# Head sums and small transposes on VectorE in place of TensorE's transposes, the 257th keys projected once a layer, and one dense expert part fewer

## The chip, the cores and the metric

The kernel runs on one core of a Trainium2 chip. Everything is float32. The metric is the device time of one execution in microseconds, as the median of several runs.

## The reference

Two layers, each of cross attention, causal self attention and a mixture of experts, all behind a layer norm and added to x. x has 64 sequences of 32 tokens of width 128; the context has 64 sequences of 257 rows of width 128. There are 16 heads of 8.

```python
for layer in (0, 1):
    h = layernorm(x)
    q = h @ Wq + bq;  k = ctx @ Wk + bk;  v = ctx @ Wv + bv          # 32 queries, 257 keys a sequence
    x = x + softmax(q k^T / sqrt(8) [layer 0: doubled, or -1e9 where masked]) v @ Wo + bo
    h = layernorm(x)
    s = q k^T / sqrt(8)        # 32 x 32, causal; layer 0 adds a term of normalised Pluecker lines
    x = x + softmax(causal(s)) v @ Wo + bo
    h = layernorm(x)
    x = x + sum over the 2 best of 8 experts of weight * expert(h)   # layer 0: silu-gated 256, layer 1: relu 512
```

In layer 1 the causal mask is `s * tril - 1e10 * (1 - tril)`.

## The kernel before

**Groups and streams.** The 64 sequences go in 16 groups of four (`GB`), so a group has 128 tokens, one a partition. A job is a layer and a group, 32 jobs in all. Three jobs are in flight, in three streams with buffers of their own. Job n belongs to stream n % 3.

**The order.** Each job is cut into steps, such as `("scores", n, b)`. A step has a part on one or more engines. `step_parts` gives each part an assumed duration, `all_tasks` gives what each part needs, and `list_schedule` lays all parts out in time with weights (`BONUS`, `WHEN`). What comes out is one fixed order for each of TensorE, VectorE, ScalarE, GpSimd and the DMA queue of SP, and the PSUM bank of each TensorE step. Each engine then goes through its order and waits on semaphores. A wait therefore holds everything behind it on that engine.

**Cross attention of a group.** `kproj` and `vproj` project 256 of the 257 context rows of each sequence (1024 columns). `kvtail` (L1109, L1110) projects the four 257th rows, and VectorE puts them into the key tile KT and into vt. `ln` makes mean and variance (VectorE) and the power -1/2 (GpSimd), `lnT` normalises on VectorE (L1437), transposes on TensorE and copies on ScalarE. `qproj` makes the queries, and GpSimd spreads them over four columns a head (L1000). `scores` (L1128) is a matmul of 32 rows for each of 16 sets of (sequence, quarter of the heads); `soft` is a maximum on VectorE and an exponential with its sum on ScalarE. `ptrans` transposes the probabilities (L1135) and ScalarE copies them to PT (L1314). `pv` (L1148) multiplies them with the values, two steps a group of 32 records each.

**What closes it.** The 257th probability is not in these products. `tailV` copies it out 32 times (GpSimd, L1044), transposes that (TensorE, L1158), scales it by vt (ScalarE, L1321) and adds pv's result (VectorE, L1471). `sel` takes the reciprocal of the sums and spreads it (GpSimd, L1007), `rT` transposes that (TensorE, L1165), and `norm` multiplies (VectorE, L1485, 128 x 512). The result On has four parts, one for each head of a quarter, of which all but the own one is zero; GpSimd adds the four in two operations (L1031, L1034). `oproj` (L1171) projects, and VectorE adds x (L1490).

**Self attention.** `qk`, `kself` and `vself` make queries, keys spread by ScalarE (L1335) and values (TensorE L1184, copied by L1347). Layer 0 has the lines: `lines` (four products and differences of 96 columns on VectorE, L1495 to L1500, and the sum of squares), `linesN` (a power, GpSimd), `linesU`, `linesT`, `jlines`. `sscore` (L1210) makes scores, adds the mask and takes the maximum (VectorE), subtracts (GpSimd) and exponentiates (ScalarE). `snorm` sums and inverts (VectorE L1462, L1464) and multiplies the 128 x 512 probabilities (GpSimd, L1038). `sptrans` transposes them (TensorE, L1216) and copies (ScalarE, L1360). `spv` (L1227) is 16 products of 32 x 32 tiles. `norm` is the same as above with a constant mask.

**Experts.** Groups form parts (`PARTS`): layer 0 has 8 + 8 groups, layer 1 8 + 5 sorted groups and three dense ones. In a sorted part, `sort` gives each token two rows, `scat` writes them by expert, and tiles of 128 rows follow: 2 x groups + 7 of them, each with `wload` (384 KB in layer 0, 578 KB in layer 1), `xload`, `tT`, `tup` (L1260), `tdown` (L1268), `ystore`. `gath` and `mix` bring the results back. A dense part is one group that goes through all 8 experts, 8 tiles, and needs no sort, scatter or gather.

The rows buffers must be zero ahead of the first scatter: SP's queue writes both (L896, `rows<-xg`) before it begins its order, behind the first loads.

Of the kernel before, what the change touches and what calls it, by code (L numbers as in the profile page):

```python
# [29 lines left out]
H, DH = 16, 8  # L30
GB = 4
# [13 lines left out]
NJ = 2 * NG  # L45

# [5 lines left out]
PARTS = ((0, 0, 8, False), (0, 8, 16, False), (1, 0, 8, False), (1, 8, 13, False), (1, 13, 14, True), (1, 14, 15, True), (1, 15, 16, True))  # L52
# [25 lines left out]
for _n, _w in (("ident", 128), ("head_q", 4), ("head_n", 4), ("quad", 4), ("causal0", 32),  # L78
               ("tril", 32), ("causal1", 32), ("jmat", 128), ("head_j", 4), ("half", 1), ("mhalf", 1), ("eps", 1),
               ("before", 128), ("ones", 128), ("upto8", 64), ("iota8", 16), ("steps", GMAX), ("turn", TMAX),  # L80
               ("pair0", 2), ("mid0", 2), ("pair1", 2), ("mid1", 2)):
    CONST[_n] = (_at, _at + _w)
    _at += _w
# [18 lines left out]
TILED = {"scores": 1, "pv": 2, "vself": 2, "spv": 3}  # L102
# [19 lines left out]
def step_parts(kind, n, m):  # L122
    l = layer_of(kind, n)
    return {
        "bo": ((PE, 4 * MM), (DVE, .65)), "mask": ((POOL, 3.69), (DVE, 1.35)) if n < STREAMS else ((POOL, .97), (DVE, .52)), "mload": ((SP, .4),), "mstore": ((SP, .4),),
        "kproj": ((PE, .9), (VACT, .575)), "vproj": ((PE, 4 * MM + .03), (VACT, .47)),
        "kvtail": ((PE, .365), (DVE, .25)), "ln": ((DVE, .54), (POOL, .79)), "xpb": ((POOL, .43),),
        "lnT": ((DVE, .32), (PE, TR + .02), (VACT, .16)), "qproj": ((PE, MM + .03), (VACT, .26)),
        "bq": ((POOL, 1.01),), "scores": ((PE, .56),), "soft": ((DVE, .41 - .075 * l), (VACT, .5 - .04 * l)),
        "ptrans": ((PE, 4 * TR + .03), (VACT, .47)), "pv": ((PE, .935),),  # L130
        "tailV": ((POOL, .58), (PE, 4 * TR + .02), (VACT, 1.04), (DVE, .61)),
        "sel": ((DVE, .17), (POOL, 1.02)), "rT": ((PE, 4 * TR + .02),), "norm": ((DVE, .6), (POOL, 1.32)),
        "oproj": ((PE, MM + .05), (DVE, .21)), "qk": ((PE, 2 * MM + .02), (VACT, .26), (POOL, 1.03)), "kself": ((VACT, 1.37),),
        "vself": ((PE, .37), (VACT, .17)), "lines": ((PE, 3 * MM), (VACT, .38), (DVE, 1.3)),
        "linesN": ((POOL, 2.88),), "linesU": ((DVE, .22),),
        "linesT": ((PE, TR + .02), (VACT, .16), (POOL, 1.03)), "jlines": ((PE, MM + .02), (VACT, 1.04)),
        "sscore": ((PE, 4 * MM * (2 - l) + .03), (DVE, 1.27 + .66 * l), (POOL, 1.05), (VACT, .53)),
        "snorm": ((DVE, .89), (POOL, 1.05)), "sptrans": ((PE, 4 * TR + .03), (VACT, .47)), "spv": ((PE, .92),),
        "route": ((PE, .16), (DVE, (.8 if l and is_dense(n) else 1.2) + .2 * l), (VACT, .2)), "gates": ((DVE, .75),),
        "sort": ((PE, .8), (DVE, 3.7)), "scat": ((POOL, 1.2),), "gath": ((POOL, 1.25),), "mix": ((DVE, 1.37),),  # L140
        "wload": ((SP, 2.4 if l else 1.6),), "xload": ((SP, .45),), "ystore": ((SP, .4),), "xstore": ((SP, .4),),
# [9 lines left out]
FREED = {"bo": DVE, "kproj": VACT, "vproj": VACT, "kvtail": DVE, "lnT": VACT, "qproj": VACT, "ptrans": VACT,  # L151
         "tailV": VACT, "oproj": DVE, "vself": VACT, "lines": VACT, "linesT": VACT, "jlines": VACT, "sscore": DVE,
         "sptrans": VACT, "route": DVE, "sort": DVE, "tT": VACT, "tdown": DVE}
FILLS = tuple(FREED) + ("scores", "rT", "qk", "tup")
FIRST = {("kproj", PE): (5.8, 9.5, 13.0), ("ln", DVE): (5.8, 9.5, 13.0), ("xpb", POOL): (5.8, 9.5, 13.0),
         ("mask", POOL): (9.5, 13.0, 20.0), ("bo", PE): (18.0,)}
BEGIN = 4.0
SP_BEGIN = 32.0
# [7 lines left out]
def all_tasks():  # L166
# [19 lines left out]
    def attention(n):  # L186
        (l, g), p = JOBS[n], n - STREAMS
        x_from = [("mix", NUMBER[0, g], 0, DVE)] if l else []
        again = p >= 0
        if n == 0:  # L190
            add("bo", 0, 0)
        if again:
            add("ctx", n, 0, ("kproj", p, 1, VACT), ("vproj", p, 1, VACT), ("kvtail", p, 0, DVE))
# [14 lines left out]
        add("kvtail", n, 0, ("kproj", n, 1, PE))  # L208
        add("ln", n, 0, *x_from, *([("lnT", p, 2, DVE)] if again else []))
        add("lnT", n, 0, ("ln", n, 0, POOL), dve=[("lnT", p, 2, VACT)] if again else [],  # L210
# [365 lines left out]
def perceiver(nc, x_d, ctx_d, mask_d, wsq_d, blob0_d, blob1_d, const_d, bcol_d, brow_d, rows_d, made_d, bias_d, out_d):  # L576
# [10 lines left out]
    with ExitStack() as ctx:  # L587
# [167 lines left out]
        def at(i, n, k):  # L755

            return i * n + k
# [994 lines left out]
```

## Time and profile before

| | us |
|---|---|
| median of 3 runs | 951.41 |
| lowest, highest | 950.03, 956.71 |
| the profiled execution: span | 952.7 |

The profile is one execution. Busy time of an engine is the time in which at least one of its instructions ran. A float32 matmul shows as two records on PE (x16 is 8 matmuls), a transpose as one. Durations of neighbouring matmuls overlap, so the time that a step takes of TensorE is read from its start to the start of the next.

### The profile page before, as it was taken

The page shows a single profiled execution, that of the slowest core. Times are in us where ns is not written, and L with a number is a line of the kernel's source. Part 1 is how long each engine was busy: PE and PEld are TensorE (multiplying, and loading weights), DVE is VectorE, ACT ScalarE, POOL GpSimd, SP SyncE. Part 2 cuts the span into 40 slices and gives each one's busy share as a digit, 9 for nine tenths or more (in the row PEclk, how much of TensorE's full clock was granted, in tenths as well). Part 3 has the DMA queues.
Part 4 walks back from the last instruction along what each step waited for, and adds up shares of the span by engine and source line. Part 5 has one row for each costly group of instructions (what it writes and reads, how often), then busy time and mean ns, then how long its engine had stood idle before and what let it go on. Part 6 is the DMA issues. An engine that isn't in the chain of part 4 may idle for free.

```text
span 952.7 us, 28854 instructions
## 1 busy us (share of the span) xinstructions
PE 858.1 (90%) x9934; PEld 694.0 (73%) x9934; DVE 689.3 (72%) x2333; ACT 708.2 (74%) x2309; POOL 566.5 (59%) x755
## 2 busy tenths in 40 slices
PE   6986999999888898998988899988889999999997
PEld 4665676667666777776766788766666888888887
DVE  3856777777777757877785677888785866755785
ACT  4975889899888657687889577888889785676422
POOL 5567666666688534587668623676578444653540
PEclk9999899999999999999999999999999999999999
DMA  8744111111142463231022176120041355788786
GB/s 242 232 118 124 40 46 46 47 48 50 48 141 68 115 183 110 79 90 38 24 69 98 43 230 177 49 74 27 24 167 36 108 153 160 239 239 250 217 285 188
DMA packets 73230, 112.46 MB, mean 118 GB/s; under 512 B 9024, under 2 KB 52672, under 8 KB 72960
## 3 DMA queue, kind: packets, MB, share of 16 engines
q1 hardware_dynamic: 69376, 103.01, 36.6%
q0 software_dynamic: 3712, 7.61, 2.8%
q8 instruction: 83, 1.36, 0.6%
q14 instruction: 59, 0.48, 0.2%
HBM read 95.36 MB, written 15.22 MB: 116 GB/s over the span
## 4 chain that ended last, share of the span: by engine, by line
PE 48%; DVE 14%; POOL 13%; ACT 11%; issue 7%; DMA 5%; SPq 1%; POOLq 0%; DVEq 0%; ACTq 0%
PE bank L1260 8%; PE bank L1268 7%; PE bank L1135 5%; PE bank L1128 4%; PE bank L1148 4%; PE bank L1210 4%; ACT P L1303 3%; POOL rows L1052 3%; PE bank L1102 3%; PE bank L1095 2%; PE bank L1227 2%; ACT P L1306 2%; ACT PT L1314 2%; POOL lrn L1014 2%; POOL rstd L978 1%
## 5 line engine op out<-in xcount | busy, mean ns | idle before, releaser
L1314 ACT COPY PT<-bank 128x512 f32<-128x512 f32 x256 | 155.8, 615 | 15.3 <-PE bank L1135 14.0
L1135 PE MATMUL bank<-cst,P 128*128 128x128 f32 x1024 | 154.2, 280 | 9.6 <-ACT P L1306 3.5
L1303 ACT ACTIVATE P<-P,nmax 128x257 f32<-128x257 f32 x256 | 133.1, 523 | 25.3 <-DVE nmax L1449 25.3
L1306 ACT ACTIVATE P<-bank,nmax 128x257 f32<-128x257 f32 x256 | 128.4, 511 | 28.0 <-DVE nmax L1453 27.6
L1135 PEld LDWEIGHTS bank<-cst,P 128*128 128x128 f32 x1024 | 115.9, 143 | 42.7 <-issue 21.4
L1449 DVE CUSTOM_DVE_ANT_0 P<-bank,maskb 128x257 f32<-128x257 f32 x256 | 111.4, 476 | 7.8 <-PE bank L1128 7.3
L1128 PE MATMUL bank<-KT,spread 32*128 32x257 f32 x1024 | 92.7, 432 | 22.9 <-ACT P L1306 5.2
L1453 DVE TENSOR_REDUCE nmax<-bank 128x1 f32<-128x257 f32 x256 | 96.0, 413 | 14.0 <-PE bank L1128 13.8
L1268 PE MATMUL bank<-blob,hT 128*128 128x128 f32 x696 | 96.9, 281 | 5.1 <-DVE hT L1627 3.0
L1260 PE MATMUL bank<-xgT,blob 128*128 128x128 f32 x688 | 90.6, 278 | 5.0 <-issue 4.0
L1268 PEld LDWEIGHTS bank<-blob,hT 128*128 128x128 f32 x696 | 85.4, 192 | 12.4 <-issue 9.2
L1000 POOL TENSOR_TENSOR spread<-qs,cst 128x512 f32<-128x512 f32 x64 | 67.0, 1047 | 39.3 <-ACT qs L1327 27.2
L1260 PEld LDWEIGHTS bank<-xgT,blob 128*128 128x128 f32 x688 | 82.6, 192 | 8.7 <-issue 7.3
L1031 POOL TENSOR_TENSOR On<-On 128x256 f32<-128x256 f32 x64 | 46.8, 732 | 67.3 <-DVE On L1485 66.8
L1095 PE MATMUL bank<-ctxT,wsq 128*128 128x512 f32 x128 | 67.7, 626 | 12.2 <-DMA ctxT<-ctx_in 7.4
L1062 POOL DMA_INDIRECT yb<-made,row x58 | 57.4, 990 | 32.9 <-issue 13.0
L1128 PEld LDWEIGHTS bank<-KT,spread 32*128 32x128 f32 x1024 | 42.3, 185 | 46.0 <-issue 31.4
L1052 POOL DMA_INDIRECT rows<-xnall,row x58 | 59.0, 1018 | 19.1 <-issue 16.1
L1148 PE MATMUL bank<-PT,V 128*32 128x128 f32 x2048 | 69.9, 278 | 0.4 <-ACT PT L1314 0.3
L1102 PE MATMUL bank<-wsq,ctxT 128*128 128x128 f32 x512 | 66.8, 279 | 0.3 <-ACT xgT L1369 0.2
L1380 ACT ACTIVATE hT<-bank,blob 128x128 f32<-128x128 f32 x128 | 36.9, 382 | 37.4 <-PE bank L1260 37.0
L1102 PEld LDWEIGHTS bank<-wsq,ctxT 128*128 128x128 f32 x512 | 61.0, 192 | 2.8 <-issue 1.8
(155 smaller groups left out, 2108.3 us busy)
## 6 DMA issues: line engine op xcount, KB each, us to landing
blob<-blob_in SPq DMA_DIRECT2D x64, 578.0 KB, 4.8
blob<-blob_in SPq DMA_DIRECT2D x46, 384.0 KB, 3.7
ctxT<-ctx_in SPq DMA_DIRECT2D x32, 514.0 KB, 3.7
maskb<-bias SPq DMA_DIRECT2D x52, 129.0 KB, 2.8
xg<-rows SPq DMA_DIRECT2D x86, 64.0 KB
made<-yt SPq DMA_DIRECT2D x86, 64.0 KB, 3.3
rows<-xg SPq DMA_DIRECT2D x2, 1472.0 KB, 13.7
bias<-hT SPq DMA_DIRECT2D x13, 129.0 KB, 2.6
```

Source lines behind the costliest of these rows:

```text
L1052: pool.indirect_dma_start(out=rows_d[p % 2], out_offset=bass.IndirectOffsetOnAxis(ap=row[p][:, k:k + 1], axis=0), in_=xnall[:, g, :], in_o ...
L1102: ins = nc.tensor.matmul(ps[:, k * 128:k * 128 + 128], ctxT[s][:, a:a + 128], w(f"v{l}"), start=True, stop=True)
L1128: nc.tensor.matmul(bank[bank_of[step, g]][:, 0:SK], BQ[s][rows, m, :, :], KT[s][rows, m, :], start=True, stop=True, tile_position=(32 * g, ...
L1135: ins = nc.tensor.transpose(ps[:, k * 128:k * 128 + 128], P[s][:, 2 * m + k // 2, (k % 2) * 128:(k % 2) * 128 + 128], ident)
L1148: ins = nc.tensor.matmul(ps[32 * g:32 * g + 32, 128 * b:128 * b + 128], V[s][:, 2 * b + k, 32 * g:32 * g + 32], PT[:, place_of[n, b][0], ( ...
L1260: ins = nc.tensor.matmul(ps[:, k * 128:k * 128 + 128], blob[q % NW][:, k * 128:k * 128 + 128], tokens, start=True, stop=True)
L1268: ins = nc.tensor.matmul(ps[:, 0:128], hT[:, q % NH, k * 128:k * 128 + 128], blob[q % NW][:, 512 + 128 * k:640 + 128 * k], start=(k == 0), ...
L1303: nc.scalar.activation(P[s][:, m, :], P[s][:, m, :], ACT.Exp, bias=nmax[s][:, m:m + 1], scale=-1.0, accum_out=sums[s][:, m:m + 1]).then_in ...
L1306: nc.scalar.activation(P[s][:, m, :], ps[:, 0:SK], ACT.Exp, bias=nmax[s][:, m:m + 1], accum_out=sums[s][:, m:m + 1]).then_inc(exp_done[s], 1)
L1314: nc.scalar.copy(PT[:, where, m % 2 * 512:m % 2 * 512 + 512], ps[:, :]).then_inc(pt_done[s], 1)
L1449: nc.vector.tensor_tensor_reduce(P[s][:, m, :], ps[:, 0:SK], mbias[s][:, b, :], mscale[s][:, b:b + 1], LOWEST, ALU.add, ALU.min, nmax[s][: ...
L1453: nc.vector.tensor_reduce(nmax[s][:, m:m + 1], ps[:, 0:SK], X, ALU.max, negate=True).then_inc(max_done[s], 1)
```

## The change

Seven things change, and the weights of the order with them.

1. Heads are stored in another sequence (`vo` permutes the columns of the value weights and the rows of the output weights). Head j of quarter g now lies in block j of the value columns, at place g, so that a product has a column block for each quarter g and a column of the mask `head_j` picks the partitions of that quarter. `pv` reads PT with a stride (`PTH`).
2. `tailV` and `rT` are gone. `sel` makes the reciprocal, a block transpose of the 257th probabilities and one of the reciprocals, both 128 x 128 on VectorE; GpSimd multiplies the first with the values of the tails.
3. `norm` is on VectorE alone: four operations of 128 x 128 that add the four masked parts, then a multiply by the transposed reciprocals.
4. In self attention the probabilities are transposed by VectorE (128 x 512) without division; `spv` is four full 128 x 128 products with a block-diagonal value tile VB, which ScalarE fills by four copies; `norm` divides.
5. The 64 tails are projected once a layer (`tails`); GpSimd copies the column of a group into KT (`ktail`).
6. The normalisation `lnT` and the lines' products move from VectorE to GpSimd, and the causal mask of layer 1 is one minimum.
7. Layer 1 has parts of 8 + 6 sorted groups and two dense ones. The zero fill is in four pieces inside SP's order.

```diff
-PARTS = (..., (1, 0, 8, False), (1, 8, 13, False), (1, 13, 14, True), (1, 14, 15, True), (1, 15, 16, True))
+PARTS = (..., (1, 0, 8, False), (1, 8, 14, False), (1, 14, 15, True), (1, 15, 16, True))
...
+                elif kind == "lnT":
+                    pool.wait_ge(rstd_step[s], at(i, 6, 2 * m + 2))
+                    if m == 0:
+                        wait(pool, xnT_done[s], i * 3 - 1)
+                    nc.gpsimd.tensor_scalar(xnall[:, g, :] if m == 2 else xn[s][:, :], xall[:, g, :], mv[s][:, 0:1], rstd[s][:, 0:1],
+                                            ALU.subtract, ALU.mult).then_inc(xn_done[s], 1)
+                elif kind == "ktail":
+                    pool.wait_ge(tails_done, 2 * l + 2)
+                    wait(pool, max_done[s], i * U)
+                    nc.gpsimd.tensor_copy(KT[s][:, :, KM], ktail[:, l, GB * g:GB * g + GB]).then_inc(ktail_done[s], 1)
...
+                    nc.gpsimd.tensor_tensor(tailp[s], weight[s], vtail[:, l, GB * g:GB * g + GB].unsqueeze(2).broadcast_to((128, GB, S)),
+                                            ALU.mult).then_inc(tail_done[s], 1)
...
+                    nc.tensor.matmul(ps[:, 0:NG * GB], w(f"k{l}"), ctx_tail[:, :], start=True, stop=True)
+                    nc.tensor.matmul(ps[:, NG * GB:2 * NG * GB], w(f"v{l}"), ctx_tail[:, :], start=True,
...
                                                        V[s][:, 2 * b + k, 32 * g:32 * g + 32],
-                                                       PT[:, place_of[n, b][0], (2 * g + k) * 128:(2 * g + k) * 128 + 128],
+                                                       PTH[:, place_of[n, b][0], :, k, g, :],
...
                     for b in range(GB):
-                        for g in range(NGR):
-                            rows = slice(32 * g, 32 * g + 32)
-                            ins = nc.tensor.matmul(ps[rows, 128 * b:128 * b + 128], VS[s][rows, b, :],
-                                                   sS[s][rows, 4 * b:4 * b + 4, :], start=True, stop=True,
-                                                   tile_position=(32 * g, 32 * g))
+                        ins = nc.tensor.matmul(ps[:, 128 * b:128 * b + 128], VB[s][:, b, :], sS[s][:, 4 * b:4 * b + 4, :],
+                                               start=True, stop=True)
...
+                    for j in range(J):
+                        rows = slice(32 * j, 32 * j + 32)
+                        ins = nc.scalar.copy(VB[s][rows, :, rows], ps[rows, 0:128].rearrange("p (b f) -> p b f", b=GB))
...
+                    nc.vector.transpose(weight[s], P[s][:, :, KM].unsqueeze(2).broadcast_to((128, U, DH))).then_inc(sel_step[s], 1)
+                    dve.wait_ge(sel_step[s], at(i, 3, 1))
+                    nc.vector.transpose(inverse[s], rsum[s][:, :].unsqueeze(2).broadcast_to((128, U, DH))).then_inc(sel_step[s], 1)
+                elif kind == "sptrans":
+                    dve.wait_ge(self_act[s], at(i, 1, 1))
+                    nc.vector.transpose(sS[s][:, :, :], sP[s][:, :, :]).then_inc(selfT_done[s], 1)
...
+                    if m == 0:
+                        nc.vector.scalar_tensor_tensor(On[s], products[:, :, 0, :], own[:, 0:1], tailp[s], ALU.mult,
+                                                       ALU.add).then_inc(on_done[s], 1)
+                    else:
+                        nc.vector.tensor_scalar(On[s], products[:, :, 0, :], own[:, 0:1], None, ALU.mult).then_inc(on_done[s], 1)
+                    for g in range(1, NGR):
+                        dve.wait_ge(on_done[s], k + g)
+                        nc.vector.scalar_tensor_tensor(On[s], products[:, :, g, :], own[:, g:g + 1], On[s], ALU.mult,
+                                                       ALU.add).then_inc(on_done[s], 1)
...
+                    nc.vector.tensor_tensor(On[s], On[s], inverse[s], ALU.mult).then_inc(on_done[s], 1)
...
-            for k in range(2):
-                sp.dma_start(rows_d[k].rearrange("(t p) d -> p t d", p=128),
-                             xg[:, 0, :].unsqueeze(1).broadcast_to((128, TMAX, 128))).then_inc(rows_clear, 16)
+                elif kind == "zero":
+                    a, b = [TMAX * (m // 2 + k) // (NZ // 2) for k in range(2)]
+                    sp.dma_start(rows_d[m % 2][128 * a:128 * b, :].rearrange("(t p) d -> p t d", p=128),
+                                 xg[:, 0, :].unsqueeze(1).broadcast_to((128, b - a, 128))).then_inc(rows_clear, 16)
...
+    vo = np.arange(D).reshape(NGR, J, DH).transpose(1, 0, 2).reshape(-1)
```

## Rows read from the trace of the kernel before

**Rows 1.** the page, part 1: busy us (share of the span) and instructions by engine.

```profile
PE 858.1 (90%) x9934; PEld 694.0 (73%) x9934; DVE 689.3 (72%) x2333; ACT 708.2 (74%) x2309; POOL 566.5 (59%) x755
```

**Rows 2.** span and mean granted TensorE clock of the core.

```profile
core 0: 952.7 us, clock 0.987
```

**Rows 3.** busy by stage: span, us, PE, PEld, DVE, ACT, POOL, clock, DMA share, GB/s.

```profile
50.00:100.00 50.00, 38.13 (x402) 29.16 (x402) 29.50 (x101) 32.53 (x97) 35.19 (x40) 0.91 0.44 119
100.00:250.00 150.00, 137.54 (x1705) 103.95 (x1701) 115.07 (x437) 135.26 (x434) 96.95 (x127) 1.00 0.17 47
...
600.00:720.00 120.00, 106.42 (x1355) 80.38 (x1348) 94.82 (x280) 100.78 (x326) 81.85 (x117) 1.00 0.22 69
...
830.00:950.00 120.00, 112.49 (x1144) 103.66 (x1140) 79.32 (x273) 57.12 (x195) 44.14 (x56) 1.00 0.78 240
```

**Rows 4.** the chain that ended last: start us, us, what.

```profile
136.68 1.96 PE bank L1210 x16
...
252.54 2.02 PE bank L1210 x16
```

**Rows 5.** TensorE in order of time, 200 to 225 us: start us, us, instructions.

```profile
204.00 0.34 PE L1109 MATMUL bank<-ctxT,wsq 128*128 128x4 f32 x2
...
204.43 0.47 PE L1199 MATMUL bank<-P,jscaled 128*128 128x128 f32 x2
...
208.19 0.60 PE L1158 MATMUL bank<-cst,tails 128*128 128x128 f32 x4
208.63 0.60 PE L1165 MATMUL bank<-cst,spread 128*128 128x128 f32 x4
...
215.93 1.08 PE L1227 MATMUL bank<-P 32*32 32x128 f32 x32 [0.28 <-issue]
216.94 0.72 PE L1128 MATMUL bank<-KT,spread 32*128 32x257 f32 x8
```

**Rows 6.** TensorE in order of time, expert tiles near the end.

```profile
936.06 1.06 PE L1260 MATMUL bank<-xnT,blob 128*128 128x128 f32 x8
936.96 1.06 PE L1268 MATMUL bank<-blob,hT 128*128 128x128 f32 x8
937.85 1.06 PE L1260 MATMUL bank<-xnT,blob 128*128 128x128 f32 x8
```

**Rows 7.** groups of instructions: busy us, mean ns of one, idle before.

```profile
L1321 ACT ACTIVATE On<-bank,vt 128x128 f32<-128x128 f32 x128 | 37.2, 391 | 13.0 <-PE bank L1158 12.7
...
L1360 ACT COPY P<-bank 128x512 f32<-128x512 f32 x32 | 18.9, 592 | 8.4 <-PE bank L1216 8.2
...
L1490 DVE TENSOR_TENSOR xall<-bank,xpb 128x128 f32<-128x128 f32 x64 | 18.3, 286 | 14.2 <-PE bank L1171 13.8
...
L1462 DVE TENSOR_REDUCE sums<-P 128x16 f32<-128x512 f32 x32 | 21.7, 677 | 4.0 <-ACT P L1357 3.9
...
L1485 DVE TENSOR_TENSOR On<-bank,cst 128x512 f32<-128x512 f32 x32 | 22.0, 688 | 13.2 <-PE bank L1227 12.8
...
L1437 DVE TENSOR_SCALAR xn<-xall,mv,rstd 128x128 f32<-128x128 f32 x64 | 26.2, 411 | 8.7 <-POOL rstd L978 6.9 <-ACT xnT L1294 0.9 <-issue 0.3
...
L992 POOL TENSOR_TENSOR xpb<-xall,bo 128x128 f32<-128x128 f32 x64 | 29.3, 460 | 16.8 <-DVE xall L1490 16.5
```

**Rows 8.** ScalarE in order of time, at 221 us.

```profile
220.92 0.27 ACT L1347 COPY P<-bank 128x128 f32<-128x128 f32 x1
221.07 1.54 ACT L1335 ACTIVATE P<-bank,kbias,cst 128x128 f32<-128x128 f32 x4
```

**Rows 9.** VectorE and GpSimd in order of time, at 221 us.

```profile
220.83 0.98 DVE L1498 TENSOR_TENSOR P<-P 128x96 f32<-128x96 f32 x1
...
220.63 1.07 POOL L1000 TENSOR_TENSOR spread<-qs,cst 128x512 f32<-128x512 f32 x1 [1.52 <-ACT qs L1327]
```

**Rows 10.** the page, part 6: DMA issues, count, KB each, us to landing.

```profile
rows<-xg SPq DMA_DIRECT2D x2, 1472.0 KB, 13.7
```

**Rows 11.** TensorE in order of time, at 98 us.

```profile
98.20 1.93 PE L1227 MATMUL bank<-P 32*32 32x128 f32 x32
```

More of the change, by code:

```diff
@@ L101 @@
 MM, TR = 0.227, 0.1125
-TILED = {"scores": 1, "pv": 2, "vself": 2, "spv": 3}
+TILED = {"scores": 1, "pv": 2, "vself": 2}
 SWITCH = 0.1
@@ L150 @@
 BANKS = {"scores": NGR, "pv": 1, "spv": 1}
[L151 to L156, printed above, removed]
+FREED = {"bo": DVE, "kproj": VACT, "vproj": VACT, "tails": DVE, "lnT": VACT, "qproj": VACT, "ptrans": VACT,
+         "oproj": DVE, "vself": VACT, "lines": VACT, "linesT": VACT, "jlines": VACT, "sscore": DVE,
+         "route": DVE, "sort": DVE, "tT": VACT, "tdown": DVE}
+FILLS = tuple(FREED) + ("scores", "qk", "tup")
+FIRST = {("kproj", PE): (5.8, 10.5, 17.0), ("ln", DVE): (5.8, 10.5, 17.0), ("xpb", POOL): (5.8, 10.5, 17.0),
+         ("mask", POOL): (10.1, 15.0, 23.5), ("bo", PE): (20.0,), ("tails", PE): (5.0,)}
 BEGIN = 4.0
-SP_BEGIN = 32.0
+SP_BEGIN = 22.0
 def banks_of(kind, n, m):
@@ L189, in attention @@
         again = p >= 0
+        if g == 0:
+            add("tails", n, 0, *([("tails", 0, 0, PE), ("bo", 0, 0, PE)] if l else []))
         if n == 0:
             add("bo", 0, 0)
+            for k in range(NZ):
+                add("zero", 0, k)
         if again:
-            add("ctx", n, 0, ("kproj", p, 1, VACT), ("vproj", p, 1, VACT), ("kvtail", p, 0, DVE))
+            add("ctx", n, 0, ("kproj", p, 1, VACT), ("vproj", p, 1, VACT))
         ctx = [("ctx", n, 0, SP)] if again else []
@@ L207, in attention @@
             add("vproj", n, m, ("kproj", n, 1, PE), *([("pv", p, PAIRS - 1, PE)] if again else []))
-        add("kvtail", n, 0, ("kproj", n, 1, PE))
-        add("ln", n, 0, *x_from, *([("lnT", p, 2, DVE)] if again else []))
-        add("lnT", n, 0, ("ln", n, 0, POOL), dve=[("lnT", p, 2, VACT)] if again else [],
+        add("ktail", n, 0, ("tails", NUMBER[l, 0], 0, DVE), *([("soft", p, U - 1, DVE)] if again else []))
+        add("ln", n, 0, *x_from, *([("lnT", p, 2, POOL)] if again else []))
+        add("lnT", n, 0, ("ln", n, 0, POOL), pool=[("lnT", p, 2, VACT)] if again else [],
             pe=[("route", p, 0, PE)] if again else [])
@@ L214, in attention @@
         for b in range(GB):
-            add("scores", n, b, *([] if b else [("bq", n, 0, POOL), ("kproj", n, 1, VACT), ("kvtail", n, 0, DVE)]))
+            add("scores", n, b, *([] if b else [("bq", n, 0, POOL), ("kproj", n, 1, VACT), ("ktail", n, 0, POOL)]))
             for u in range(NGR * b, NGR * b + NGR):
@@ L222, in attention @@
                 add("pv", n, b // 2, ("ptrans", n, 2 * b + 1, VACT), *([] if b > 1 else [("vproj", n, 1, VACT)]))
[L223 to L226 removed]
+        add("sel", n, 0, ("soft", n, U - 1, VACT), ("bo", 0, 0, DVE), pool=[("tails", NUMBER[l, 0], 0, DVE)])
         for m in range(2):
@@ L256, in experts @@
                 for m in range(2):
-                    add("scat", n, m, ("sort", p, 0, DVE))
+                    add("scat", n, m, ("sort", p, 0, DVE), ("zero", 0, NZ - 1, SP))
         else:
```

388 lines of the change are left out of this document (152 added, 236 removed).

## The prediction

> **What bounds the kernel now.** I read four views in this order. First the page's busy line and the mean clock of the core [rows 1, 2]: TensorE is busy 858.1 us of 952.7, ScalarE 708.2, VectorE 689.3, GpSimd 566.5, and TensorE ran at a mean 0.987 of full clock. Then the busy time by stage [rows 3], because the average hides two kinds of stretch. From 100 to 250 us only attention of layer 0 runs: TensorE 137.54 of 150 (92%), ScalarE 135.26 (90%), VectorE 115.07 (77%). From 600 to 720 us, attention of layer 1, it is 89, 84 and 79%. Where expert tiles run, as from 830 to 950, TensorE is at 94% and ScalarE at 48%. Third the chain that ended last [rows 4]: in the attention stretch the same step (the self scores of a group) comes back at 136.68 and, five groups later, at 252.54, so one group costs 23.17 us. In that period TensorE works 0.917 x 23.17 = 21.2 us, ScalarE 0.902 x 23.17 = 20.9, VectorE 0.767 x 23.17 = 17.8, GpSimd 0.646 x 23.17 = 15.0. So TensorE is the bound, everywhere, but in the pure attention of layer 0 ScalarE stands right behind it. Last the matmuls in order of time, for what a step takes of TensorE from its start to the start of the next.
>
> **TensorE per group.** The transposes of the 257th probabilities (tailV) start at 208.19 and the next step at 208.63: 0.44 us. The transposes of the softmax weights (rT) are the same four instructions, 0.44; those of the self probabilities (sptrans) again, 0.44 [rows 5]. The tail projection (kvtail) holds TensorE from 204.00 to 204.43, 0.43 us, although it has only 4 columns. All four leave. The self products (spv) take 1.01 us now, 215.93 to 216.94, as 32 records of small tiles; they become four full 128x128x128 products. Four such products are an up or a half of a down step of an expert tile: 936.06 to 936.96 and 936.96 to 937.85, 0.90 us [rows 6]. Sum: 3 x 0.44 + 0.43 + 0.11 = 1.86 us a group, 59.5 us over 32 groups. The two projections of all tails that come instead cost under 1 us in all: 58.5.
>
> **ScalarE per group.** Out go the four scaled copies of tailV (391 ns each, 37.2 us in 32 groups, so 1.16 a group) and the 512-wide copy of sptrans (18.9 / 32 = 0.59) [rows 7]. In come four copies of 32 partitions in place of one of 128. The present one takes 0.27 us but starts only 0.15 before the next instruction [rows 8]. Four cost 0.6 if they overlap so and 1.1 if not; I take 0.7, nearer to the start-to-start distance, so +0.55. Net 1.16 + 0.59 - 0.55 = 1.2 less: 20.9 becomes 19.7 (19.6 to 20.1).
>
> **VectorE per group.** Out: three normalisations (lnT) of 0.41, the 512-wide add of tailV and both 512-wide multiplies of norm at 0.69 [rows 7], in layer 0 the four 96-wide products of the lines, one of which took 0.98 [rows 9], in layer 1 a 512-wide mask step: at least 1.23 + 2.07 + 0.98 = 4.3. In: norm becomes four 128-wide operations on PSUM and one multiply, twice a group. A 128-wide one with a PSUM source is 0.286, a 512-wide one 0.69 [rows 7]: splitting one wide operation in four costs 1.14 instead of 0.69. So 2 x (4 x 0.286 + 0.35) = 3.0. Block transposes occur nowhere in the trace; the nearest rows are the same widths of other operations, 0.286 for 128 (three of them) and 0.68 for 512 (one) [rows 7]. I take these, 1.54, and as upper bound twice that, 3.1; a lower bound is half. Net about +0.2 to +0.3, with the bounds -0.5 to +1.8: VectorE goes from 17.8 to about 18.
>
> One more cost sits on the final multiply, which reads two tiles in SBUF. At 220.83 such an operation of VectorE took 0.98 us where 128 elements usually take 0.29 [rows 7], and ended within 0.2 us of a GpSimd operation that had started at 220.63 and took 1.07 [rows 9]: it was held. With GpSimd busy 65% of the time and about half of a 1 us operation left, that is 0.3 us a time, 0.6 a group, VectorE at 18.7 us. The Trainium skill (SBUF — State Buffer, section Who interferes with whom) states this as a rule: a VectorE instruction with two SBUF inputs and a GpSimd instruction that reads SBUF exclude each other for the whole instruction. By that rule the trace agrees, and the change takes as many such pairs away (the lines' products) as it adds.
>
> **GpSimd and the queues.** GpSimd loses 512-wide operations of about 1.07 (the selection, the softmax division) and the two sums of norm, and gets 128-wide ones of 0.46 [rows 7, 9]: three normalisations, the tail product, four 96-wide line products, the copy of a key column. About 5 us leave and 4 come; 15.0 becomes 14, no bound. The new wait for the previous scores of the stream before the key column (ktail) stands in GpSimd's order: behind it wait the query spreading and normalisations of the other two streams, and the first score matmul waits for it. Its work is done a whole period earlier as a rule, so nothing; if it came last each time, 0.3 us a group. The normalisation moved to GpSimd stands right behind the power that it needs, so VectorE's queue loses a wait that its soft steps stood behind. The five operations of norm are one place in VectorE's order; the soft steps of the other streams, and ScalarE's exponentials behind them, wait for its 1.5 us.
>
> **Expert tiles of layer 1.** Group 13 goes from a dense part (8 tiles) to the sorted one (17 tiles become 19): 64 tiles become 58. One costs 0.90 + 0.89 us of TensorE [rows 6]. Six are 10.7 us, less two transposes of tokens, 0.3: 10.4. By bytes it is six loads of 578 KB less, 3.5 MB, at the 240 GB/s of the last stretch [rows 3] up to 14. The last sort, scatter and gather now wait for one group more, and 16 dense tiles (29 us of TensorE) instead of 24 cover them; I take that as enough for its 12 gathers and count nothing.
>
> **Start.** Both zero fills of 1472 KB (13.7 us each to land [rows 10]) are cut in four and leave the head of SP's queue for a place in its order; mask staging begins earlier. From 50 to 100 us TensorE is busy only 38.13 us at clock 0.91 [rows 3]. A third of those 12 idle us might come back, or the pieces might delay context loads as much. I take 0, with -4 to +3.
>
> **The sum.** In layer 0 the period should go by what both engines shed. If TensorE sets it: 21.2 - 1.86 = 19.3 us of work at the same 91.7%, 21.1, 2.0 less. If ScalarE does: 23.17 x 19.7 / 20.9 = 21.8, 1.3 less. The middle, 1.6, on 16 groups is 26. In layer 1 ScalarE has more room: 1.86 on 16 groups is 30. With 10 for the tiles that is 66. The profiled execution is 952.7 us and the median of the runs 951.4, so nothing to convert: 952.7 - 66 = **887 us**.
>
> **Rivals.** (1) ScalarE and VectorE set the pace in all attention: 1.1 us a group in place of 1.7, because four partition-sliced copies don't pipeline (20.1 on ScalarE) and VectorE's five-step norms stand before the soft steps. 35 + 10 = 45, so 907. For it: ScalarE's 90% now. Against: the chain has far more TensorE than ScalarE pieces. (2) Everything goes with TensorE and the shorter chains (no transposes and copies between the softmax and the projection, no change of engine inside norm) fill idle time as well: 2.0 x 32 + 12 + 4 = 80, so 872. (3) A moving operand in four runs of 32 instead of one of 128: the pv products now read PT with a stride, and no matmul of the trace does. Nothing if only elements count; if it doubled the two pv steps of a group (each 32 records like spv, 1.0 us), 2 x 32 = 64 us come back: 951, no change. (4) The other side, slower: the clock. With lighter work TensorE has more gaps, and after gaps it ran at the lower level, 1.2 instead of 2.4 GHz: the first such matmuls of a self product took 1.93 us where 1.08 is usual [rows 5, 11]. That is 0.85 us lost for each us of work. To turn 66 us of gain into 10 of loss, 76 / 0.85 = 89 us of work must run so, about 170 us of the span, a mean clock below some 0.91, against 0.987 now [rows 2]. The rows show lower clock only beside waits of mask loading and between stages, so this is unlikely. (5) The order of steps is planned anew with other weights; a worse one could cost some per cent, and the trace can't say: 915 to 945.
>
> **How the numbers follow.** Forecast as summed (876 to 898): 0.50. ScalarE/VectorE-bound, to 915: 0.20. TensorE all through, 865 to 876: 0.15. Strided operand: 0.04. Clock: 0.03. Poor order: 0.08. The range takes the first three and part of the last: 866 to 920. Within 1%, about what a measurement of this kernel tells from nothing, I put most of the strided case and a little of the poor order, 0.06; slower 0.04; faster 0.90.
>
> **What would show it.** TensorE busy about 790 us; no transposes at the three lines; four spv matmuls in 0.9 us; the period of a group in layer 0 at 21 to 22 us; ScalarE near 670, VectorE 680 to 720, GpSimd near 500 us; 58 loads of 578 KB; block transposes near 0.29 and 0.68 us; pv steps still 1.0 us. Wrong would be a period above 22.5, ScalarE or VectorE over 93% in a stretch where TensorE is below 88%, pv at 2 us, or a mean clock below 0.95.

## The result, and the profile after

The changed kernel takes 946.7 us (median of 20 runs, 941.9 to 953.3) where the kernel before takes 951.1 (20 runs, 947.6 to 957.2). The ratio is 0.9951, with a 95% interval of 0.9933 to 0.9969: about half a per cent faster, 4.7 us instead of the 66 forecast. 887 was wrong, and 947 lies outside the range.

The work did go where the forecast said. The page's busy line after, then the chain that ended last as shares by engine:

```profile
PE 821.4 (87%) x8568; PEld 648.7 (69%) x8568; DVE 681.4 (72%) x2425; ACT 683.9 (72%) x2235; POOL 526.3 (56%) x762
...
PE 27%; DVE 20%; POOL 19%; ACT 14%; issue 12%; DMA 6%; SPq 1%; POOLq 0%; DVEq 0%; ACTq 0%
```

Against [rows 1], TensorE has 36.7 us less to do, ScalarE 24, VectorE 8, GpSimd 40, but the span is only 8 us shorter: TensorE stands idle 123 us instead of 95. In the chain no engine has more than 27%. In the kernel before it was:

```profile
PE 48%; DVE 14%; POOL 13%; ACT 11%; issue 7%; DMA 5%; SPq 1%; POOLq 0%; DVEq 0%; ACTq 0%
```

This share goes with the time only loosely: of the kernels below, e7, which is 31 us faster, has 26% for TensorE, and e6, as slow as this one, 44%. The clock, in the line of the core:

```profile
core 0: 944.6 us, clock 0.960
```

It was 0.987 [rows 2]. The same stages as in [rows 3]:

```profile
50.00:100.00 50.00, 36.76 (x344) 27.39 (x342) 35.47 (x133) 30.58 (x94) 36.95 (x48) 0.90 0.41 118
100.00:250.00 150.00, 128.77 (x1369) 94.52 (x1371) 101.41 (x396) 121.61 (x390) 86.15 (x131) 0.91 0.15 44
...
600.00:720.00 120.00, 105.22 (x1183) 79.28 (x1181) 93.30 (x305) 99.21 (x322) 74.43 (x110) 0.97 0.23 74
830.00:940.00 110.00, 101.36 (x1001) 94.30 (x998) 71.42 (x253) 48.06 (x171) 47.56 (x57) 1.00 0.85 266
```

From 100 to 250 us every engine has become less busy, TensorE 86% for 92, ScalarE 81 for 90, VectorE 68 for 77, GpSimd 57 for 65. A new bound would show as one engine that became busier; here all wait more. The self scores of a group, in TensorE's order of time (start, us, instructions), show the pace:

```profile
112.38 0.46 PE L1185 MATMUL bank<-P,spread 128*128 128x128 f32 x2
...
257.05 0.41 PE L1185 MATMUL bank<-P,spread 128*128 128x128 f32 x2
```

Between these two lie six groups, the third to the ninth: 144.67 / 6 = 24.1 us each, where the kernel before had 23.17 [rows 4] and the forecast wanted 21 to 22. That holds for this stretch. From the third to the sixteenth group, with the first expert tiles of layer 0 in between, the self scores lie 349.9 us apart and 352.3 in the kernel before. Now the groups of instructions that the change brought or touched (busy us, mean ns of one, idle before; of the scalar_tensor_tensor line 192 of its 224):

```profile
L1447 DVE SCALAR_TENSOR_TENSOR heads<-bank,cst,heads 128x128 f32<-128x128 f32 x192 | 67.4, 351 | 6.8
...
L1454 DVE TENSOR_TENSOR heads<-heads 128x128 f32<-128x128 f32 x64 | 21.6, 337 | 6.7
...
L1420 DVE STREAM_TRANSPOSE P<-P 128x512 f32<-128x512 f32 x32 | 22.1, 690 | 5.6 <-ACT P L1318 5.6
L1428 DVE STREAM_TRANSPOSE heads<-rsum 128x128 f32<-128x128 f32 x32 | 10.0, 312 | 1.1
L1414 DVE STREAM_TRANSPOSE heads<-P 128x128 f32<-128x128 f32 x32 | 8.1, 253 | 0.0
...
L1307 ACT COPY VB<-bank 32x128 f32<-32x128 f32 x128 | 32.6, 255 | 5.1 <-PE bank L1159 3.7
...
L973 POOL TENSOR_SCALAR xn<-xall,mv,rstd 128x128 f32<-128x128 f32 x64 | 51.4, 804 | 3.3
L992 POOL TENSOR_TENSOR xpb<-xall,bo 128x128 f32<-128x128 f32 x64 | 29.1, 458 | 83.9 <-DVE xall L1458 83.3 <-DVE bo L1359 0.4
...
L1138 PE MATMUL bank<-PT,V 128*32 128x128 f32 x2048 | 70.3, 279 | 1.5 <-ACT PT L1280 1.2
L1194 PE MATMUL bank<-P,VB 128*128 128x128 f32 x256 | 37.6, 293 | 4.3 <-issue 2.7 <-ACT PT L1280 0.7 <-ACT P L1272 0.7
```

Three of them are dearer than both my terms and what `step_parts` plans for them. **norm**: five dependent operations, 4 x 0.39 from start to start and 0.29 behind them, 1.86 us on the mean of its start-to-next distances (planned 1.30, forecast 1.50), 64 times. **lnT on GpSimd**: 0.80 (planned 0.45, forecast 0.46), 96 times. **vself on ScalarE**: four copies one behind the other, 1.05 (planned 0.55, forecast 0.7), 32 times:

```profile
204.26 1.05 ACT L1307 COPY VB<-bank 32x128 f32<-32x128 f32 x4
205.33 0.37 ACT L1283 ACTIVATE qs<-bank,bcol 128x128 f32<-128x128 f32 x1
```

What that does in the fixed order is seen in the chain of work that ended last, from 158 us on:

```profile
158.36 1.12 PE bank L1138 x32
159.51 0.36 DVE heads L1441
...
160.28 0.36 DVE heads L1447
160.67 0.36 DVE heads L1447
161.33 0.30 DVE st L1389
162.19 0.56 POOL rstd L966
162.75 0.42 POOL xpb L992
163.40 0.55 POOL rstd L966
164.05 1.59 POOL xn L973 x2
165.78 0.30 PE bank L1104
```

From the end of the products (159.48) to the transposition that TensorE does next in this chain (165.78) it is 6.3 us, all of it on VectorE and GpSimd. The links belong to several groups: VectorE's sums of one group (L1441, L1447) stand in its order ahead of the statistics of another (L1389), and GpSimd, which gets two groups' variances one after the other, has two powers, a residual sum and two normalisations of 0.8 us to do. TensorE goes on meanwhile with what its order holds, until it meets a step that isn't ready. Its waits for the changed steps, and the longest one of GpSimd (us in total, times, longest):

```profile
POOL xpb L992 <- DVE xall L1458: 83.3, 23, 9.2
...
PE bank L1146 <- DVE heads L1454: 16.2, 29, 1.8
PE bank L1104 <- POOL xn L973: 11.3, 24, 1.2
```

Of what TensorE's matmuls wait for, these two stand first: the end of norm and the output of lnT, the two steps that the change made long.

### The profile page after: what moved, and what is told of

The parts are those of the page before. It is cut to its first block, busy times and chain, and to the rows that moved or that the text cites. A ratio compares the mean times of both kernels' runs of the same rounds, so it can differ in the third digit from the quotient of the medians.

```text
span 944.6 us, 26105 instructions
## 1 busy us (share of the span) xinstructions
PE 821.4 (87%) x8568; PEld 648.7 (69%) x8568; DVE 681.4 (72%) x2425; ACT 683.9 (72%) x2235; POOL 526.3 (56%) x762
## 4 chain that ended last, share of the span: by engine, by line
PE 27%; DVE 20%; POOL 19%; ACT 14%; issue 12%; DMA 6%; SPq 1%; POOLq 0%; DVEq 0%; ACTq 0%
POOL rows L1044 5%; DVE heads L1447 4%; PE bank L1226 4%; ACT P L1269 4%; PE bank L1125 4%; PE bank L1234 4%; PE bank L1118 3%; PE bank L1185 3%; ACT PT L1280 2%; POOL lrn L1024 2%; POOL rstd L966 2%; ACT P L1272 2%; PE bank L1138 2%; POOL xn L973 2%; DMA yb<-made,row 2%
## 5 line engine op out<-in xcount | busy, mean ns | idle before, releaser
L1125 PE MATMUL bank<-cst,P 128*128 128x128 f32 x1024 | 163.5, 288 | 13.6 <-ACT P L1269 6.9
L1280 ACT COPY PT<-bank 128x512 f32<-128x512 f32 x256 | 151.1, 597 | 19.8 <-PE bank L1125 17.9
L1125 PEld LDWEIGHTS bank<-cst,P 128*128 128x128 f32 x1024 | 120.6, 148 | 48.4 <-issue 25.1
L1272 ACT ACTIVATE P<-bank,nmax 128x257 f32<-128x257 f32 x256 | 124.5, 493 | 36.5 <-DVE nmax L1406 35.5
L1118 PE MATMUL bank<-KT,spread 32*128 32x257 f32 x1024 | 97.0, 448 | 33.3 <-ACT P L1272 5.9
L1234 PE MATMUL bank<-blob,hT 128*128 128x128 f32 x648 | 91.7, 281 | 3.5 <-DVE hT L1582 2.3
L1234 PEld LDWEIGHTS bank<-blob,hT 128*128 128x128 f32 x648 | 79.8, 191 | 11.3 <-issue 7.6
L992 POOL TENSOR_TENSOR xpb<-xall,bo 128x128 f32<-128x128 f32 x64 | 29.1, 458 | 83.9 <-DVE xall L1458 83.3
L1447 DVE SCALAR_TENSOR_TENSOR heads<-bank,cst,heads 128x128 f32<-128x128 f32 x192 | 67.4, 351 | 6.8
L1094 PEld LDWEIGHTS bank<-wsq,ctxT 128*128 128x128 f32 x512 | 63.6, 196 | 7.5 <-issue 6.4
```

Source lines behind the costliest of these rows:

```text
L1094: ins = nc.tensor.matmul(ps[:, k * 128:k * 128 + 128], ctxT[s][:, a:a + 128], w(f"v{l}"), start=True, stop=True)
L1118: nc.tensor.matmul(bank[bank_of[step, g]][:, 0:SK], BQ[s][rows, m, :, :], KT[s][rows, m, :], start=True, stop=True, tile_position=(32 * g, ...
L1125: ins = nc.tensor.transpose(ps[:, k * 128:k * 128 + 128], P[s][:, 2 * m + k // 2, (k % 2) * 128:(k % 2) * 128 + 128], ident)
L1234: ins = nc.tensor.matmul(ps[:, 0:128], hT[:, q % NH, k * 128:k * 128 + 128], blob[q % NW][:, 512 + 128 * k:640 + 128 * k], start=(k == 0), ...
L1272: nc.scalar.activation(P[s][:, m, :], ps[:, 0:SK], ACT.Exp, bias=nmax[s][:, m:m + 1], accum_out=sums[s][:, m:m + 1]).then_inc(exp_done[s], 1)
L1280: nc.scalar.copy(PT[:, where, m % 2 * 512:m % 2 * 512 + 512], ps[:, :]).then_inc(pt_done[s], 1)
```

## The experiments

Unless the order is named as the edit, every engine keeps the order of the changed kernel. For the expectations I laid the planner's steps out in time once more, each engine's order kept and each step beginning when its engine, its inputs and its bank are free. This is the replay. With the planner's own durations it ends at 850 us for the changed kernel, with those measured in the trace at 904. On the chip the kernels derived from the changed one ended 37 to 46 us after their replays. Effects are ratios to the kernel before on the same chip, times 951; "less" is against the changed kernel's 0.9951. The clock is that of the profiled run.

| kernel | median us | ratio (95%) | clock | against the changed |
|---|---|---|---|---|
| e1_norm | 922.7 | 0.9726 (0.9677 to 0.9776) | 0.970 | 21 less |
| e2_lnT | 929.6 | 0.9816 (0.9771 to 0.9861) | 0.972 | 13 less |
| e3_vself | 941.4 | 0.9906 (0.9866 to 0.9947) | 0.958 | 4 less |
| e4_all3 | 900.4 | 0.9507 (0.9446 to 0.9568) | 0.968 | 42 less |
| e5_spv2 | 961.2 | 1.0129 (1.0077 to 1.0181) | 0.964 | 17 more |
| e6_fill | 944.2 | 0.9947 (0.9919 to 0.9975) | 0.973 | same |
| e7_retuned | 916.6 | 0.9624 (0.9606 to 0.9642) | 0.973 | 31 less |
| e8_dve | 928.3 | 0.9770 (0.9741 to 0.9799) | 0.978 | 17 less |
| e9_before_retuned | 953.7 | 1.0023 (0.9999 to 1.0047) | 0.984 | - |
| e10_own_durations | 931.6 | 0.9793 (0.9777 to 0.9809) | 0.969 | 15 less |
| e11_own_cheap | 887.9 | 0.9322 (0.9254 to 0.9390) | 0.973 | 60 less |
| e12_retuned_fill | 920.1 | 0.9666 (0.9605 to 0.9727) | 0.977 | 27 less |

**The three dear steps, together and one by one.**

> The changed kernel with its order of work kept and three of its steps made cheaper, the three whose one occurrence in the profile costs more than the duration the order was planned with: the normalisation of the attention output on VectorE (planned 1.30 us, 1.85 in the profile, 64 times) adds only one of its three further heads, so it has 3 instructions instead of 5; the layer norm on GpSimd (planned 0.45, 0.80, 96 times) multiplies by the reciprocal deviation and leaves the mean in; the four block copies of the 257th values on ScalarE (planned 0.55, 1.05, 32 times) are two. TensorE's work is not touched. Theory A (the added work on the three other engines, dearer than planned, makes the fixed order wait): the time falls from 947 to between 885 and 910 us; a replay of the fixed order with these durations gives 48 us less, 899. Theory B (the lower granted clock, 0.960 against 0.987, is the cause by itself): at most 5 us faster, clock still 0.96. Theory C (TensorE's own work sets the time, the others are covered): within 5 us of 947.

```diff
-                    for g in range(1, NGR):                     # norm (e1)
+                    for g in range(1, 2):
...
-                    nc.gpsimd.tensor_scalar(xn, xall[:, g, :], mv[s][:, 0:1], rstd[s][:, 0:1], ALU.subtract, ALU.mult)   # lnT (e2)
+                    nc.gpsimd.tensor_tensor(xn, xall[:, g, :], rstd[s][:, 0:1].broadcast_to((128, D)), ALU.mult)
...
-                    for j in range(J):                          # vself (e3)
+                    for j in range(2):
```

900.4 us, at the place that theory A gave. The page and the chain's shares of this kernel:

```profile
PE 803.8 (89%) x8568; PEld 642.8 (72%) x8568; DVE 642.4 (71%) x2297; ACT 663.0 (74%) x2171; POOL 484.4 (54%) x762
...
PE 50%; ACT 15%; DVE 10%; issue 8%; POOL 8%; DMA 7%; SPq 1%; POOLq 0%; DVEq 0%; ACTq 0%
```

TensorE has the same 8568 records and holds 50% of the chain. Among its waits the end of norm and xn no longer lead. (The copies that are halved here are those of the self attention's own values into VB, not of the 257th values.)

> The changed kernel with the normalisation on VectorE alone cut from five instructions to three (two of the three masked adds left out, so two of the heads' sums are missing); order and everything else as they were. Theory A: this is the largest of the three dear steps, a replay of the fixed order gives 27 us less: 910 to 930 us. Theory B and theory C: within 5 us of 947, since TensorE's work is the same and VectorE is busy only 72% of the span.

922.7. A norm now takes 1.05 to 1.13 us, so VectorE's order has 64 x 0.75 = 48 us less in it (its busy time falls by 42), and 21 of them come off the time.

> The changed kernel with the layer-norm step on GpSimd alone made cheap: a multiplication of the group by the broadcast reciprocal deviation (the mean is not subtracted), which takes what the residual additions on GpSimd take, about 0.45 us, in place of 0.80, 96 times. Order and TensorE's work as they were. Theory A: the 0.35 us too many per step count only where the normalised group is what is late; a replay of the fixed order gives 12 us less, 930 to 938. Theories B and C: within 5 us of 947, GpSimd is busy only 56% of the span.

929.6. GpSimd's step falls to 0.40, 38 us less on an engine that is busy 56% of the span, and 13 come off.

> The changed kernel with two of the four block copies of the own values on ScalarE left out (their blocks stay zero), 32 times 0.5 us less on ScalarE. Order and TensorE's work as they were. Theory A: a replay of the fixed order gives 6.5 us less, 938 to 943; the three cheap steps together gave 46 us, so this one should be the smallest of the three. Theories B and C: within 3 us of 947.

941.4. 32 x 0.53 = 17 us less on ScalarE, 4 off the time, with intervals that just overlap, so that nothing at all isn't excluded: the smallest of the three at any rate. Theory C is out with the first of these. So is theory B as the whole cause: of the 42 us that the three bring together, the clock's rise from 0.960 to 0.968 can account for a few (see the clock, below).

**More work on TensorE.**

> The changed kernel with the four matmuls of the 257th query's values issued twice in each of the 32 places (the second set writes the same values again). One set takes about 0.9 us, so TensorE gets 29 us more work. Theory C (TensorE's work is the time, one for one): 947 + 29 = 976 us. Theory A (TensorE waits in many places for the others, part of the added work falls into waits): 960 to 970, a replay of the fixed order gives 19 us more. Theory B (the low clock comes from TensorE's idle time): clock up from 0.960 and less than 15 us slower.

```diff
-                    for b in range(GB):
+                    for b in tuple(range(GB)) * 2:
```

The doubled matmuls are those of spv, the self attention's own values, not the 257th query's. TensorE's busy time goes from 821.4 to 845.6, 24 us, and the time by 17. So in this order and at these steps a us is worth 0.7 on TensorE (17/24), 0.45 on VectorE (21/48), 0.33 on GpSimd (13/38) and about 0.25 on ScalarE (4/17, with the overlap just named). No step costs its full length. There is no single bound, only an order in which all wait for one another. What a us costs depends on where it stands: the next kernel gives TensorE 30 us more, ahead of its waits, and takes no longer.

**The clock.**

> The changed kernel with matmuls added whose results are overwritten before anyone reads them: two ahead of the wait in front of each transposition of the normalised attention output and one ahead of the wait in front of each set of layer-norm transposes, 224 in all, so that TensorE works where it would have waited. Theory B (the clock alone holds the gain back): the granted clock rises from 0.960 to 0.98 or more and the time falls by 5 to 20 us although TensorE has more to do. Theory A: the clock may rise, but the waits stay, and the time is within 8 us of 947 or longer. Theory C: 15 to 25 us slower, the added work.

```diff
+                    for k in range(2):                          # ahead of oproj's wait; one more ahead of lnT's
+                        nc.tensor.matmul(ps[:, 128 * k + 128:128 * k + 256], w("q0"), w("q0"), start=True, stop=True)
                     pe.wait_ge(on_done[s], at(i, 10, 5 * m + 5))
```

The clock rose from 0.960 to 0.973, TensorE's busy time from 821.4 to 851.7, and the time stayed. Neither are 5 us or more won, nor is anything lost by the added work, both changes taken together. It says that TensorE had 30 us to give away; by itself it doesn't price the clock, since both moved at once. The repeat on the best order:

> The changed kernel in the order planned with measured durations (917 us, granted clock 0.973), with two matmuls whose results are overwritten ahead of the wait in front of each transformed attention output, 128 in all, so that TensorE works where it waits. Theory B: the granted clock rises to 0.98 or more and the time falls under 912. Theory A: the clock rises a little and the time stays between 912 and 922. Theory C: 15 us slower, about 932.

The edit is the first of the two. 920.1 against 916.6, clock 0.977 against 0.973; the intervals overlap. No gain either.

The repeated runs say more, since one and the same kernel gets a somewhat different clock each time. The 20 runs of the changed kernel lie between 941.9 us at 0.966 and 953.3 at 0.958; a straight line through them falls by 5.8 us for 0.01 of clock (standard error 1.2). Over 125 runs of all kernels, each taken against the mean of its own set, it is 5.2 us (0.4). This shows that the two go together and not which causes which. Taken as a price, the difference between the changed kernel (median clock 0.962) and the kernel before (0.986 to 0.987 in most sets) is an estimated 12 to 14 us. In e6 the median clock is 0.976, 0.014 up, which would be 7 to 8 us less, so the 30 us of added matmuls may have cost about that much.

**The order.** The weights of the planner were searched again, with the durations as the only other edit. TensorE's durations are corrected with the three dear ones, so this kernel doesn't separate them:

```diff
-        "lnT": ((POOL, .45), ...),  "norm": ((DVE, 1.3),),   "vself": ((PE, .32), (VACT, .55)), "lines": (..., (POOL, 1.5)),
+        "lnT": ((POOL, .8), ...),   "norm": ((DVE, 1.84),),  "vself": ((PE, .39), (VACT, 1.05)), "lines": (..., (POOL, 1.6)),
...
-        "scores": ((PE, .56),), "pv": ((PE, .935),), "ptrans": ((PE, 4 * TR + .03), ...
+        "scores": ((PE, .65),), "pv": ((PE, 1.01),), "ptrans": ((PE, .51), ...
```

> The changed kernel, every instruction as it was, with only the order of the work planned anew: the planner's durations are set to what the profile shows (the normalisation 1.84 us in place of 1.30, the layer norm on GpSimd 0.80 in place of 0.45, the own values on ScalarE 1.05 in place of 0.55, and TensorE's steps where they were short), and its weights are searched again with these. Theory A (the order waits because it was planned with too short durations): the plan ends 30 us before the old order does with the same durations (874 against 904), so about 917, between 905 and 930. Theory B (clock): only as far as the granted clock rises above 0.960. Theory C (TensorE's work): within 5 us of 947, as nothing is taken away.

916.6 us with the very same instructions: 3.8% faster than the kernel before, 3.3% faster than the changed one, and the fastest here of the kernels that leave nothing out. Its page:

```profile
PE 804.9 (88%) x8568; PEld 640.3 (70%) x8568; DVE 682.3 (74%) x2425; ACT 680.6 (74%) x2235; POOL 525.9 (57%) x762
```

> The changed kernel, every instruction as it was, with the order searched again but with the durations it was planned with, the short ones. Its plan ends 8 us earlier by these (842 against 850) and, with the measured durations put in, at 894 against 904 of the old order and 874 of the order planned with the measured ones. Theory A: 932 to 942, a third of the gain of planning with measured durations. Rival (it is the searching, not the durations, that gains): as fast as that one, within 4 us of it.

The edit is the weights alone. 931.6: searching again with the short durations wins 15 us, and the right durations another 16. Both count; the old order was not the best one even by its own plan. Each figure comes from one search, and how much two searches with the same durations differ was not tried; the replay had put the two orders 20 us apart (894 and 874).

> The kernel before, every instruction as it was, with its order planned anew as in the first kernel of this set: durations from its own profile, weights searched again as long. Theory A says that the kernel before loses little by its planned durations: the plan ends at 927 where the old order ends at 929 with the same durations, so 945 to 953. If planning anew were worth 30 us by itself, whatever is changed, this one falls to 920 too.

```diff
-        "lines": ((PE, 3 * MM), (VACT, .38), (DVE, 1.3)), "scores": ((PE, .56),), "pv": ((PE, .935),), ...
+        "lines": ((PE, .7), (VACT, .38), (DVE, 2.25)),    "scores": ((PE, .65),), "pv": ((PE, 1.01),), ...
```

953.7, no gain for the kernel before. Its order already was about as good as this search finds, the changed kernel's was not.

> One part of the change undone: the layer norm's subtract-and-multiply goes back from GpSimd (0.80 us) to VectorE (0.32), 96 times, and the order is planned anew with the measured durations. Theory A: the plan ends at 884, 10 us after the one that leaves it on GpSimd, so 920 to 932; faster than the changed kernel, since the order no longer counts on 0.45 us for a step of 0.80. A rival to it: GpSimd's dearness is itself what costs, so that this kernel is the fastest of all, under 915.

```diff
-                    nc.gpsimd.tensor_scalar(xnall[:, g, :] if m == 2 else xn[s][:, :], xall[:, g, :], ...   # in GpSimd's branch
+                    nc.vector.tensor_scalar(xnall[:, g, :] if m == 2 else xn[s][:, :], xall[:, g, :], ...   # in VectorE's
```

928.3. Here one such step takes 0.40 us on the mean (median 0.345) in place of 0.80:

```profile
L1394 DVE TENSOR_SCALAR xn<-xall,mv,rstd 128x128 f32<-128x128 f32 x64 | 25.5, 399 | 12.5 <-POOL rstd L971 11.9
```

The rival is out: the step costs half as much and the kernel is 12 us slower than the retuned one, where the replay had said 10. VectorE is now busy 77% of the span and the fuller engine; that this is the reason is likely and not shown. The Trainium skill (GPSIMD Engine Reference, section 3.1 Elementwise — side-by-side cycle accounting) measured a tensor_tensor add of 2048 float32 elements at 1.96 times VectorE's time on GpSimd. The traces show about that ratio for this tensor_scalar, 0.80 to 0.40, but the cheaper step did not make the faster kernel. Both orders come from one search each, so a part of the 12 us can be the search's.

**The kernel that was forecast.**

> The order searched again with the planner's own, short durations, and the three steps made as cheap as it takes them (normalisation with three instructions instead of five, layer norm on GpSimd as one multiplication that leaves the mean in, two of the four copies of the own values). This is the kernel that the forecast of 887 us in effect spoke of. Theory A: the plan replayed with these durations ends at 848, where the kernels run so far all end 40 to 46 us after such a replay: 886 to 896. Theory B (the clock): not under 915. Theory C (TensorE's work): within 5 us of 932, the time of the same order with the dear steps.

The edits are the order of e10_own_durations and the three of e4_all3. Its page:

```profile
PE 794.8 (90%) x8568; PEld 637.3 (72%) x8568; DVE 640.5 (72%) x2297; ACT 662.4 (75%) x2171; POOL 484.5 (55%) x762
```

887.9 us, with the clock at 0.973 and not back at 0.987. (The replays of the kernels so far had ended 37 to 46 us before the chip, not 40 to 46 as the expectation has it.) That it lands on the forecast's 887 is in part luck, for three reasons. Its norm (1.1 us) is cheaper than the 1.50 of my term, which by the replay is worth 11 us. Its order fits its steps, which mine did not ask for. And its period in layer 0 is not the forecast one: the self scores of its third and ninth group lie 135.65 us apart, 22.6 us a group and not 21 to 22. More than forecast came off elsewhere.

```profile
100.93 0.78 PE L1189 MATMUL bank<-P,spread 128*128 128x128 f32 x2
...
236.58 0.46 PE L1189 MATMUL bank<-P,spread 128*128 128x128 f32 x2 [0.17 <-ACT P L1302]
```

## Why the prediction was wrong, point by point

**The step that failed** is the sum: "in layer 0 the period should go by what both engines shed", at the same 91.7% for TensorE. It counted added work on VectorE and GpSimd as free because neither is the bound. The period went from 23.17 to 24.1 while TensorE's share fell to 86%, the sign of being wrong that the prediction had named (a period above 22.5). Its other signs did not show in the profiled run. The 60 us between 887 and 947 are these:

- **Three terms mis-sized**, norm 1.50 (measured 1.86), lnT 0.46 (0.80), vself 0.7 (1.05). With my sizes in place of the measured ones the replay of the old order ends 37 us earlier, 867 for 904. On the chip the somewhat deeper cuts gave 42 in the old order and 45 in the new one (e10 to e11).
- **The order**: 15 us (e10), or 18 with the cheap steps (e4 to e11).
- **The rest** is 60 - 37 - 15 = 8 us by this sum, and 11 by e11 with the price of its cheaper norm. It is not traced. The clock is a candidate: e11 stands 0.014 below the kernel before, an estimated 7 to 8 us. The clock is also inside the other two items, as it rose with them.

**TensorE per group.** The transposes and kvtail went, as said. spv hardly got cheaper: of the 26 whose eight records stand together, seven hold TensorE for 0.89 to 0.90 us until the next step, as forecast, but the median is 1.00, where 1.01 stood before [rows 5]. Most of the 0.11 a group is not there. TensorE's busy 821 was forecast at 790. The same 8568 records take 811.7 at clock 0.969 and 804.9 at 0.973, so much of that gap goes along with the clock.

**ScalarE.** 684 for 670. The bound "1.1 if not" was the truth; I took the value nearest to a start-to-start distance of one 128-wide copy, and the four copies don't overlap, 4 x 0.26.

**VectorE.** 681 is in the forecast's 680 to 720, by two errors that cancel: norm dearer (a scalar_tensor_tensor is 0.351, not the 0.286 of the add it was priced by, and in a dependent row each start is 0.39 after the last), the hold by GpSimd rarer. Of the last multiply:

```profile
L1454 DVE TENSOR_TENSOR heads<-heads x64: 291/293/1591, 37.5 to 915.7; 128x128 f32<-128x128 f32 x64
```

Shortest, median and longest, in ns: some are held (1.59), as the row of before was, but the mean is 0.337, 0.04 above the median and not 0.3. The block transposes took what their widths had suggested, 0.25 and 0.31 at 128 columns and 0.69 at 512.

**GpSimd.** 526 for 500, and 96 x (0.80 - 0.46) = 33 more than accounts for it. "Right behind the power that it needs" was true and beside the point; a step on the way of every layer norm had become 0.34 us longer than forecast.

**Tiles and start.** 58 loads, as said, and nothing came back at the start: the third group's self scores begin at 112.38 us, and at 112.93 before. Neither was tried alone.

**The rivals.** (1) ScalarE and VectorE as pace: no, both are less busy than before. But its two reasons, four sliced copies that don't overlap and five-step norms that others wait behind, are among what the runs showed; its 907 priced them too low. (2) TensorE all through and shorter chains: no, the chains became longer. (3) The strided operand costs nothing: 279 ns a record, 278 before. (4) The clock fell, from 0.987 to 0.960, with the stretch from 100 to 250 us at 0.91:

```profile
170.00:180.00 10.00, 8.56 (x50) 5.79 (x51) 7.22 (x32) 6.08 (x21) 7.71 (x10) 0.59 0.01 2
180.00:190.00 10.00, 9.76 (x88) 7.80 (x87) 5.94 (x24) 7.97 (x29) 2.99 (x4) 0.73 0.13 35
```

Here TensorE, after waits of 1.84 and 0.76 us, ran at the lower level for a while: a self score took 3.28 us, 1.79 in other places. But the clock came up by itself in e1, e2 and e4 (0.968 to 0.972), where waits were shortened, and raising it by idle matmuls won nothing. What it costs alone is not shown; the estimate from the repeated runs is 12 to 14 us, and as a check the replays end 37 to 46 us before the chip for the changed kernels and 22 and 27 for the kernel before and its retuned form, at 0.987 and 0.984, so up to some 20 us could be the clock's. (5) "The order of steps is planned anew; a worse one could cost some per cent": this was the right kind, priced at 915 to 945 and given 0.08. It need not have been left to a small chance: `step_parts` of the kernel says 1.30 for norm and 0.45 for lnT, and my own rows gave 1.50 for the first. That comparison, planned duration against row, was not made.

## What to carry to other kernels

When a hand-written or planned order fixes who waits for whom, moving work off the busiest engine can be worth less than its sum, and work on an engine that is only 56 or 72% busy is not free: here it cost about a quarter to a half of its length. So price the added steps as links of a chain, not as load, and compare the planner's assumed durations with the trace for each new step; after such a change measure the new steps and plan again, which here gave 31 us without a changed instruction, about half of it by the new search alone.

## What the runs showed of the hardware

- GpSimd's tensor_scalar with two per-partition operands on 128 x 128 takes 0.80 us, a tensor_tensor of the same size 0.46, and one with a broadcast operand 0.40.
- ScalarE's four copies of 32 partitions x 128 follow one another at 0.26 us; a copy of 128 partitions took 0.27 in all [rows 8]. So here the number of partitions didn't enter the price of a copy, and the number of copies did.
- Five dependent 128 x 128 operations on VectorE start 0.39 us apart, though each is recorded with 0.35.
- A float32 block transpose takes VectorE about as long as an add of the same width: 0.25 and 0.31 us against 0.29 at 128 columns, 0.69 against 0.69 at 512.
- Runs of one and the same kernel with a clock lower by 0.01 took 5 to 6 us longer, of about 950.
